# Routed tiles: the bias added by VectorE at the copy-out instead of by a TensorE product

## The chip, the cores and the metric

One core of one Trainium2 chip. The metric is the device time of one execution in microseconds, as the median of several runs. The engines are TensorE (PE in the rows, its weight loads PEld), VectorE (DVE), ScalarE (ACT), GpSimd (POOL) and SyncE (SP, which only issues transfers); a "q" behind a name (ACTq, PEldq) is that engine's own instruction queue with its register instructions and transfers.

## What is computed

64 sequences, each of 197 tokens of an image and 32 of a text, become 128-wide tokens; a gated attention follows, and then a mixture of experts, which the change is about: two shared experts for every token, and eight routed experts of which each token takes its best two.

```python
t = x.reshape(-1, d)
hs = gelu(einsum('td,nfd->ntf', t, sw1) + sb1[:, None, :])
shared = einsum('ntf,ndf->td', hs, sw2) + sb2.sum(axis=0)
probs = softmax(t @ gate_w.T + gate_b)
top_v, top_i = top_k(probs, 2)
cw = zeros_like(probs).at[arange(T)[:, None], top_i].add(top_v)
hr = gelu(einsum('td,efd->etf', t, rw1) + rb1[:, None, :])
oe = einsum('etf,edf->etd', hr, rw2) + rb2[:, None, :]   # rb2: the bias in question
routed = einsum('etd,te->td', oe, cw)
return (shared + routed)
```

Widths: d = 128, f = 512, 8 routed experts, rb2 is 8 x 128 numbers.

## The kernel before

It is written in Bass: every engine has its own program, and semaphores (`x.then_inc(s, 1)`, `wait_ge(s, n)`) join them. The order on an engine is the order in which its program was written.

The first stage embeds and attends, 32 pairs of sequences. Each pair's rows are scattered by GpSimd into slots in device memory, sorted by expert. For 18 of the pairs the shared experts follow ("early"); then come the routed tiles, 122 of 256 token slots each, every tile belonging to one expert; then the shared experts of the other 14 pairs ("late"), in which the routed results are gathered and summed as well.

A tile t passes these steps, each on its own engine:

- SyncE, `load_tile`: reads the tile's first row number (`tile_base`) into a register, with a bounds check (L1568), and issues the load of the transposed tokens `xT_r` (L1573) and of the tags `tags_r`, each slot's weight and destination row (L1574). Eight buffers.
- TensorE, `up`: twelve products 128x256 (L1941 to L1943) in fp16 parts (high x high, high x low, low x high), `up_done` after each half. `down(t-2)` stands behind `up(t)`: a product of `ones` and `b2` that puts the bias into the bank (L1956), then 24 products 128x128 (L1964 to L1966), then `down_done`. Two banks alternate for the down product; `down(t)` waits for `y_ready` of tile t-2.
- ScalarE, `step`: four gelus (L1731) of tile t, then `out_y(t-2)` (L1722), which waits for `down_done`, copies the bank to `y_sb` and scales each row by its weight on the way; it signals `y_ready`.
- VectorE, `step`: `split(t)` makes the fp16 high and low parts of the gelu (L1853, L1855; `hid_ready`), `y_rows(t)` converts the destination rows (L1844).
- GpSimd: two indirect scatters per tile (L1645) of `y_sb` to `y_dram`, after `y_ready`.

The expert of a tile selects columns of the weights at run time (`bass.ds(e, ...)`), so TensorE and ScalarE have register instructions between their products. `b2` is made once: its fp32 row is broken into two fp16 parts, loaded in two partitions of a zeroed space (memset L469), and turned into one fp16 table by GpSimd in four steps (L538 to L544), one for each of the pairs 3 to 6.

Of the kernel before, what the change touches and what calls it, by code (L numbers as in the profile page):

```python
# [23 lines left out]
FP16 = mybir.dt.float16  # L24
# [6 lines left out]
P = 128  # L31
# [36 lines left out]
B2_LO = 32  # L68
B2_COLS = EXPERTS * HID
B2_STEPS = 5  # L70
# [43 lines left out]
def build(nc, xmain, xrest, tokw_main, tokw_rest, txt, tokb, token, pos, emb2, emb3, emb4,  # L114
# [6 lines left out]
    with ExitStack() as keep:  # L121
        def sbuf(name, shape, dt=FP32):
# [14 lines left out]
        b2 = sbuf("b2", [P, B2_COLS], FP16)  # L137
# [6 lines left out]
            nc, keep, bank, acc, w_shared, w_routed, b1, ident, top8, slot_2nd, tag_2nd, region_at, next_at, ones, b2, shared_col, x_cols, row_bufs, slot_1st,  # L144
            xmain, xrest, tokw_main, tokw_rest, txt, tokb, token, pos, emb2, emb3, emb4, w_rel, uv_w, o_w, gamma, beta, g, res,
            gate_w, gate_b, ffn_w, ffn_b1, shared_b2, routed_b2, x2t_dram, x2r_dram, slots_dram)
        experts = experts_and_combine(
            nc, keep, done, bank, acc, w_shared, w_routed, b1, ident, top8, slot_2nd, tag_2nd, region_at, next_at, ones, b2, shared_col, x_cols,
            row_bufs, x2t_dram, x2r_dram, slots_dram, y_dram, out)
# [29 lines left out]
def embed_and_attend(nc, keep, bank, acc, w_shared, w_routed, b1, ident, top8, slot_2nd, tag_2nd, region_at, next_at, ones, b2, shared_col,  # L179
                     x_cols, row_bufs, slot_1st, xmain, xrest, tokw_main, tokw_rest, txt, tokb, token, pos, emb2, emb3, emb4,  # L180
                     w_rel, uv_w, o_w, gamma, beta, g, res, gate_w, gate_b, ffn_w, ffn_b1, shared_b2, routed_b2,
                     x2t_dram, x2r_dram, slots_dram):

    with ExitStack() as ctx:
# [73 lines left out]
        b2_space = acc[:, NCH - 32:NCH, :].rearrange("p c d -> p (c d)")  # L258
        b2_in = b2_space[:, 0:2 * B2_COLS].rearrange("p (h c) -> p h c", h=2)
        b2_low = b2_space[:, 2 * B2_COLS:2 * B2_COLS + B2_COLS // 2].bitcast(FP16)  # L260

# [47 lines left out]
        b2_zeroed, b2_loaded, b2_up = sem("b2_zeroed"), sem("b2_loaded"), sem("b2_up")  # L309
# [54 lines left out]
        def sync(sp, between):  # L364
# [24 lines left out]
            sp.wait_ge(b2_zeroed, 1)  # L389
            for n, row in enumerate((0, B2_LO)):  # L390
                sp.dma_start(b2_in[row:row + 1, n, :], routed_b2[0:1, :]).then_inc(b2_loaded, 16)
# [54 lines left out]
        def gpsimd(pool, between):  # L446
# [22 lines left out]
            pool.memset(b2_space[:, 0:2 * B2_COLS], 0.0).then_inc(b2_zeroed, 1)  # L469
# [60 lines left out]
            def sum_biases(n):  # L530

                if n > 0:
                    pool.wait_ge(b2_up, n)
                if n == 0:
                    pool.wait_ge(b2_loaded, 64)
                    pool.tensor_tensor(shared_col[:, 0:1], shared_col[:, 0:1], shared_col[:, 1:2], ALU.add).then_inc(b2_up, 1)
                elif n == 1:
                    pool.tensor_copy(b2[:, :], b2_in[:, 0, :]).then_inc(b2_up, 1)  # L538
                elif n == 2:
                    pool.tensor_copy(b2_low[:, :], b2_in[:, 1, :]).then_inc(b2_up, 1)  # L540
                elif n == 3:
                    pool.tensor_tensor(b2_low[:, :], b2_in[:, 1, :], b2_low[:, :], ALU.subtract).then_inc(b2_up, 1)
                elif n == 4:
                    pool.tensor_tensor(b2[:, :], b2[:, :], b2_low[:, :], ALU.add).then_inc(b2_up, 1)  # L544
# [19 lines left out]
            def step(i, p, j, q):  # L564
# [25 lines left out]
                if isinstance(i, int) and 2 <= i < 2 + B2_STEPS:  # L590
                    sum_biases(i - 2)
# [831 lines left out]
def experts_and_combine(nc, keep, done, bank, acc, w_shared, w_routed, b1, ident, top8, slot_2nd, tag_2nd, region_at, next_at, ones, b2, shared_col,  # L1423
                        x_cols, row_bufs, x2t_dram, x2r_dram, slots_dram, y_dram, out):
# [3 lines left out]
    with ExitStack() as ctx:  # L1428
# [30 lines left out]
        rows_s = row_bufs  # L1459
        gel_s = gel_all[:, 0:4 * PAIR_SEQ].rearrange("p (j f n) -> p j f n", j=2, f=2)  # L1460
# [23 lines left out]
        y_ready, row_set = sem("y_ready"), sem("row_set")  # L1484
        y_out = [sem(f"y_out{n}") for n in range(Y_TILES)]
# [65 lines left out]
        def sync(sp):  # L1551
# [130 lines left out]
        def scalar(act):  # L1682
# [65 lines left out]

            out_y(TILES - 2, (TILES - 2) % 8)
# [10 lines left out]
            for k in range(LATE_PAIRS):  # L1760
                for f in range(NG):
                    late.gelu(act, k, f)
                    if k == 0 and f == 3:
# [22 lines left out]
        def vector(dve):  # L1786
# [69 lines left out]

            def step(t, s8, four):
                split(t, s8)
# [3 lines left out]

# [221 lines left out]
```

## Time and profile before

| | us |
|---|---|
| median of 3 runs (lowest, highest) | 1396.84 (1389.56, 1409.23) |
| the profiled execution | 1405.18 |
| its span | 1403.5 |
| embedding and attention, early shared experts | 0 to about 783 |
| routed tiles, first and last row table | 788.7 to 1256.4 |
| late shared experts and the sum | about 1263 to 1403 |

Over the whole span TensorE is busy 86%, VectorE 68%, GpSimd 61%, ScalarE 55%. These shares are means over stages that differ: in the tile stage no engine comes near its full time, in the last stage TensorE does. A line of the trace gives the start, the duration, the engine, the source line, what is written from what, and in brackets how long the engine had stood idle before it and which event ended that. "Remote" and "issue" there name no engine: with "issue" the profile shows nothing that the engine waited for.

### The profile page before, as it was taken

To read this page: it belongs to the slowest core of one execution; us is meant where nothing else is said; L and a number is where in the kernel's file an instruction comes from. 1 tells how busy PE (TensorE), PEld (TensorE's weight loads), DVE (VectorE), ACT (ScalarE), POOL (GpSimd) and SP (SyncE) were. 2 spreads that over 40 slices of the span, in tenths; PEclk is the share of its full clock that TensorE was granted. 3 is DMA by queue.
4 is the path that set the end of the run, shared out by engine and by line. 5 is a ranking of instruction groups with operands and counts; after the bars stand their busy time and mean duration, and the time that the engine had idled before them with its cause. 6 is when DMAs were issued, how large, how long until landed. Compare 5 with 4: busy or idle time off the path is not lost.

```text
span 1403.5 us, 31733 instructions
## 1 busy us (share of the span) xinstructions
PE 1207.5 (86%) x9318; PEld 891.0 (63%) x9318; DVE 959.3 (68%) x2483; ACT 776.5 (55%) x1836; POOL 853.6 (61%) x808
## 2 busy tenths in 40 slices
PE   7998988888787788889997987888888888889998
PEld 4776767676666567545543666667766677665555
DVE  5787878887766667899765654545555454558997
ACT  2665556565435445555543555555555555557887
POOL 5446766666665564678876255756556555556664
PEclk9999999999999989999998999999999999999999
DMA  6354545455543432443442333433333232317998
GB/s 185 86 148 135 143 132 139 135 147 143 139 119 100 126 86 76 116 115 105 119 124 58 67 70 63 76 66 67 73 66 72 66 72 64 70 38 152 205 211 164
DMA packets 242871, 152.10 MB, mean 108 GB/s; under 512 B 153852, under 2 KB 221561, under 8 KB 242708
## 3 DMA queue, kind: packets, MB, share of 16 engines
q1 hardware_dynamic: 201684, 102.21, 29.1%
q0 software_dynamic: 36992, 40.97, 13.2%
q10 hardware_dynamic: 4032, 6.88, 1.8%
q8 instruction: 85, 1.39, 0.4%
q14 instruction: 78, 0.64, 0.2%
HBM read 70.74 MB, written 56.32 MB: 91 GB/s over the span
## 4 chain that ended last, share of the span: by engine, by line
PE 30%; POOL 27%; issue 27%; another core or an unknown queue 5%; ACT 4%; DVE 4%; DMA 1%; ACTq 0%; POOLq 0%; SPq 0%; DVEq 0%
POOL slots_dram L515 9%; POOL slots_dram L1634 6%; PE bank L1943 4%; PE bank L1941 3%; PE bank L1942 3%; PE bank L1966 3%; PE bank L1964 3%; POOL rstd L556 3%; PE bank L1965 3%; ACT gel_all L1731 2%; POOL rstd L562 2%; POOL slots_dram L525 2%; POOL emb L485 2%; PE bank L1392 1%
## 5 line engine op out<-in xcount | busy, mean ns | idle before, releaser
L1645 POOL DMA_INDIRECT y_dram<-y_sb,y_row x244 | 283.0, 1160 | 217.1 <-ACT y_sb L1722 156.5
L1853 DVE CAST hid_all<-gel_all 128x1024 f16<-128x1024 f32 x122 | 90.5, 742 | 222.8 <-ACT gel_all L1731 216.8
L1731 ACT ACTIVATE gel_all<-bank,b 128x256 f32<-128x256 f32 x488 | 194.9, 488 | 51.3 <-remote 20.6
L1359 ACT ACTIVATE gel_all<-bank,b 128x458 f32<-128x458 f32 x256 | 154.3, 640 | 102.4 <-PE bank L1353 53.1
L1964 PE MATMUL bank<-w_part_hi,hid_all 128*128 x976 | 183.3, 226 | 11.8 <-issue 11.7
L1966 PE MATMUL bank<-w_part_hi,hid_all 128*128 x976 | 182.3, 227 | 11.8 <-issue 11.7
L1965 PE MATMUL bank<-w_part_lo,hid_all 128*128 x976 | 182.6, 227 | 4.4 <-issue 4.4
L1722 ACT ACTIVATE y_sb<-bank,tags_r 128x128 f32<-128x128 f32 x244 | 77.4, 377 | 168.9 <-remote 158.0
L515 POOL DMA_INDIRECT slots_dram<-row_bufs,slot_1st x128 | 133.5, 1043 | 40.7 <-issue 37.6
L1941 PE MATMUL bank<-xT_r,w_part_hi 128*128 128x256 f16 x488 | 138.0, 283 | 17.8 <-issue 13.8
L1855 DVE TENSOR_TENSOR hid_all<-gel_all,hid_all 128x1024 f16<-128x1024 f32 x122 | 149.5, 1225 | 4.2
L1943 PE MATMUL bank<-xT_r,w_part_lo 128*128 128x256 f16 x488 | 137.2, 281 | 15.3 <-issue 15.2
L1942 PE MATMUL bank<-xT_r,w_part_hi 128*128 128x256 f16 x488 | 137.3, 281 | 14.6 <-issue 13.7
L1370 DVE TENSOR_TENSOR hid_all<-gel_all,hid_all 128x916 f16<-128x916 f32 x128 | 142.4, 1113 | 4.4
L1634 POOL DMA_INDIRECT slots_dram<-row_bufs,slot_2nd x92 | 110.7, 1203 | 32.4 <-issue 27.7
L1368 DVE CAST hid_all<-gel_all 128x916 f16<-128x916 f32 x128 | 89.7, 700 | 50.3 <-ACT gel_all L1359 37.4
L1194 PE MATMUL bank<-kern,v_sb 112*128 112x229 f32 (+1 forms) x512 | 122.5, 386 | 1.3 <-ACT v_sb L975 1.1
L1090 PE MATMUL bank<-xin,tokw 126*128 126x392 f32 (+1 forms) x320 | 116.2, 511 | 1.8 <-DMA xin<-in_xrest 1.3
L1194 PEld LDWEIGHTS bank<-kern,v_sb 112*128 112x128 f32 (+1 forms) x512 | 103.7, 206 | 21.5 <-issue 8.8
L1169 PE MATMUL bank<-xnT,uvw 128*128 128x458 f16 x288 | 74.2, 367 | 43.6 <-ACT v_sb L975 29.9
L1964 PEld LDWEIGHTS bank<-w_part_hi,hid_all 128*128 128x128 f16 x976 | 99.0, 101 | 17.9 <-issue 16.4
L1654 POOL DMA_DIRECT2D scratch<-y_dram x64 | 81.0, 1904 | 45.5 <-DMA scratch<-y_dram 44.5
(189 smaller groups left out, 2936.7 us busy)
## 6 DMA issues: line engine op xcount, KB each, us to landing
xin<-in_xmain SPq DMA_DIRECT2D x32, 771.8 KB
x2r_dram<-row_bufs SPq DMA_DIRECT2D x32, 260.0 KB, 2.6
x2t_dram<-x2T SPq DMA_DIRECT2D x32, 240.0 KB
x_cols<-x2t_dram ACTq DMA_DIRECT2D x28, 240.0 KB
row_bufs<-x2r_dram SPq DMA_DIRECT2D x23, 260.0 KB
stage<-in_ffn_w SPq DMA_DIRECT2D x20, 256.0 KB
xin<-in_xrest SPq DMA_DIRECT2D x32, 128.6 KB
y_dram<-y_sb,y_row POOLq DMA_INDIRECT x244
```

Source lines behind the costliest of these rows:

```text
L515: pool.indirect_dma_start(out=slots_dram, in_=rows_1st[0:m, buf, c, :], in_offset=None, out_offset=bass.IndirectOffsetOnAxis(ap=slot_1st[0 ...
L1194: last = pe.matmul(av_bank[img][:, e * SEQ:(e + 1) * SEQ], v_sb[0:rows, img, c, e * P:(e + 1) * P], kern[0:rows, img, c, :], start=c == 0, ...
L1359: act.activation(self.gel[:, f // 2 % 2, f % 2, :], self.up_dst(k, f), ACT.Gelu, bias=self.b1[:, f:f + 1]).then_inc(self.gel_ready, 1)
L1634: pool.indirect_dma_start(out=slots_dram, in_=rows_s[0:m, b, c, :], in_offset=None, out_offset=bass.IndirectOffsetOnAxis(ap=slot_2nd[0:m, ...
L1645: pool.indirect_dma_start(out=y_dram, in_=y_sb[:, s, c, :], in_offset=None, out_offset=bass.IndirectOffsetOnAxis(ap=y_row[:, s, c:c + 1], ...
L1731: act.activation(gel[:, s8 % 2, f, :], up_bank[s8 % 2][half][:, (f % 2) * TILE:(f % 2 + 1) * TILE], ACT.Gelu, bias=of_expert(b1, SHARED * ...
L1941: pe.matmul(dst, hi, xT[:, s8, 0, :], start=True, stop=False)
L1942: pe.matmul(dst, hi, xT[:, s8, 1, :], start=False, stop=False)
L1943: last = pe.matmul(dst, lo, xT[:, s8, 0, :], start=False, stop=True)
L1964: pe.matmul(part, h_hi, w2_hi, start=False, stop=False)
L1965: pe.matmul(part, h_hi, w2_lo, start=False, stop=False)
L1966: last = pe.matmul(part, h_lo, w2_hi, start=False, stop=f == NF - 1 and c == TILE_CH - 1)
```

## The change

TensorE no longer multiplies the bias in; the first product of a tile starts the bank itself, and waits for `biased` instead of `y_ready`. VectorE gets `add_bias`, which reads the down product from PSUM, adds the fp32 bias of the tile's expert (`b2_rows`, the same 512 KB in every partition together, loaded once into space of `row_bufs` ahead of the tiles) and writes `y_sb`; it stands at the start of VectorE's step t, for tile t-3, ahead of the split of tile t, and brings three register instructions with it. ScalarE's `out_y` waits for `biased` and scales `y_sb` in place, for tile t-3 instead of t-2, behind the gelus of tile t. SyncE reads the first row number without the check. The preparation of `b2` (memset, two casts, two sums on GpSimd, two small loads) goes.

```diff
 def load_tile(t):
-    at = sp.value_load(tile_base[0:1, t:t + 1], min_val=0, max_val=SPARE)
+    at = nc.values_load(tile_base[0:1, t:t + 1], engines=(mybir.EngineType.SP,), min_val=0, max_val=SPARE,
+                        skip_runtime_bounds_check_because="VectorE bounds the starts by SPARE and none is negative")
...
     for b in range(ROWS_BUFS):
         sp.wait_ge(scattered[b], 64 * uses(b, ROWS_BUFS, PAIRS - AGAIN))
+        if b == 1:
+            sp.dma_start(b2_rows, routed_b2).then_inc(b2_in, 16)
...
 def out_y(t, s8):
-    act.wait_ge(down_done, t + 1)
-    if reaches(t, Y_TILES):
-        act.wait_ge(y_out[s8], 2 * TILE_CH * (t - s8))
+    act.wait_ge(biased, t + 1)
     for c in range(TILE_CH):
-        last = act.activation(y_sb[:, s8, c, :], down_bank[s8 % 2][:, c * HID:(c + 1) * HID], ACT.Copy,
-                              scale=tags[:, s8, c, 1:2])
+        last = act.activation(y_sb[:, s8, c, :], y_sb[:, s8, c, :], ACT.Copy, scale=tags[:, s8, c, 1:2])
     last.then_inc(y_ready, 1)
...
     gelu(t, s8, e, 1)
-    if reaches(t, LAG):
-        out_y(t - LAG, (s8 - LAG) % 8)
+    if reaches(t, LAG + 1):
+        out_y(t - LAG - 1, (s8 - LAG - 1) % 8)
...
+def add_bias(t):
+    if t == 0:
+        dve.wait_ge(b2_in, 16)
+    if t % 4 == 0:
+        experts.load(t // 4)
+    e = experts.of(t % 4, P)
+    dve.wait_ge(down_done, t + 1)
+    dve.tensor_tensor(y_sb[:, t % Y_TILES], down_bank[t % 2][:, 0:TILE_CH * HID].rearrange("p (c d) -> p c d", d=HID),
+                      b2_rows[:, bass.ds(e, HID)].rearrange("p (c d) -> p c d", c=1).to_broadcast([P, TILE_CH, HID]),
+                      ALU.add).then_inc(biased, 1)
+
 def step(t, s8, four):
+    if reaches(t, LAG + 1):
+        add_bias(t - LAG - 1)
     split(t, s8)
     y_rows(t, s8)
...
 def down(t, s8, n):
     pe.wait_ge(hid_ready, t + 1)
     if reaches(t, 2):
-        pe.wait_ge(y_ready, t - 1)
+        pe.wait_ge(biased, t - 1)
     dst = down_bank[s8 % 2][:, 0:TILE_CH * HID]
-    pe.matmul(dst.rearrange("p (c d) -> p c d", d=HID), ones[:, :],
-              b2[:, bass.ds(e, HID)].rearrange("p (c d) -> p c d", c=1).to_broadcast([P, TILE_CH, HID]),
-              start=True, stop=False)
...
-            pe.matmul(part, h_hi, w2_hi, start=False, stop=False)
+            pe.matmul(part, h_hi, w2_hi, start=f == 0 and c == 0, stop=False)
```

In the order rows below `rup_done`, `rhid_ready`, `rdown_done`, `rgel_ready` are the tile stage's `up_done`, `hid_ready`, `down_done`, `gel_ready`; ISA rows read or set registers; "bank" is a PSUM bank. ScalarE, one step of the tile stage and the begin of the next, before:

```order
L1731 ACTIVATE gel_all<-bank,b 128x256
L1722 ACTIVATE y_sb<-bank,tags_r 128x128 [waits y_out4,rdown_done]
L1722 ACTIVATE y_sb<-bank,tags_r 128x128
L1731 REGISTER_ALU [waits rhid_ready,rup_done]
L1731 REGISTER_ALU
L1731 ISA
L1731 ACTIVATE gel_all<-bank,b 128x256
```

and the same place in the change, where the gelu has become L1712 and the scaling L1704:

```order
L1712 ACTIVATE gel_all<-bank,b 128x256
L1704 ACTIVATE y_sb<-y_sb,tags_r 128x128 [waits biased]
L1704 ACTIVATE y_sb<-y_sb,tags_r 128x128
L1506 TENSOR_LOAD experts_word
L1506 ISA x2
L1712 REGISTER_ALU [waits rhid_ready,rup_done]
L1712 REGISTER_ALU
L1712 ISA
L1712 ACTIVATE gel_all<-bank,b 128x256
```

The rows behind the gelus keep their place, but the tile they write is one older (t-3), their source is `y_sb`, and what they wait for comes from VectorE (the load of `experts_word` stands there in every fourth step, before and now).

VectorE in the tile stage, before:

```order
L1855 TENSOR_TENSOR hid_all<-gel_all,hid_all 128x1024 [waits rhid_hi]
L1844 CAST y_row<-tags_r 128x2 [waits y_out6,tile_in6]
L1853 CAST hid_all<-gel_all 128x1024 [waits rdown_done,rgel_ready]
L1855 TENSOR_TENSOR hid_all<-gel_all,hid_all 128x1024 [waits rhid_hi]
L1844 CAST y_row<-tags_r 128x2 [waits y_out7,tile_in7]
```

and in the change, with the split at L1835 and L1837, the row table at L1826, and `add_bias` at L1846:

```order
L1835 CAST hid_all<-gel_all 128x1024 [waits rdown_done,rgel_ready]
L1837 TENSOR_TENSOR hid_all<-gel_all,hid_all 128x1024 [waits rhid_hi]
L1826 CAST y_row<-tags_r 128x2 [waits y_out5,tile_in5]
L1846 REGISTER_ALU [waits rdown_done]
L1846 REGISTER_ALU
L1846 ISA
L1846 TENSOR_TENSOR y_sb<-bank,row_bufs 128x256
L1835 CAST hid_all<-gel_all 128x1024 [waits rdown_done,rgel_ready]
```

Between a row table and the next split there are now three register rows, the first with a wait for the down product, and the sum.

TensorE where an up ends and a down begins, before:

```order
L1943 MATMUL bank<-xT_r,w_part_lo 128x256
L1956 REGISTER_ALU [waits y_ready,rhid_ready]
L1956 MATMUL bank<-b,ones 128x256
L1964 REGISTER_ALU
L1964 MATMUL bank<-w_part_hi,hid_all 128x128
```

and in the change, where these lines are L1944 and L1962 to L1964:

```order
L1944 MATMUL bank<-xT_r,w_part_lo 128x256
L1962 REGISTER_ALU [waits biased,rhid_ready]
L1962 MATMUL bank<-w_part_hi,hid_all 128x128
L1963 REGISTER_ALU
L1963 MATMUL bank<-w_part_lo,hid_all 128x128
```

The wide product and one register row are gone, and the wait names the other semaphore.

## Rows read from the trace of the kernel before

**Rows 1.** Windows: start:end, length, busy PE, PEld, DVE, ACT, POOL, clock, DMA; L1844's line

```profile
788.70:1256.40 467.70, 382.98 (x4446) 328.29 (x4447) 246.42 (x366) 252.13 (x718) 275.10 (x238) 0.95 0.32 67
1264.00:1400.00 136.00, 133.61 (x728) 71.48 (x728) 121.66 (x155) 107.98 (x251) 83.91 (x67) 1.00 0.97 187
...
L1844 DVE CAST y_row<-tags_r x122: 159/163/183, 788.7 to 1256.4; 128x2 uint32<-128x2 f32 x122
```

**Rows 2.** Waits, 785 to 1262 us: total us, times, longest us

```profile
DVE hid_all L1853 <- ACT gel_all L1731: 216.8, 78, 5.7
POOL y_dram L1645 <- ACT y_sb L1722: 156.5, 82, 25.4
ACT y_sb L1722 <- remote: 155.5, 49, 5.2
```

**Rows 3.** Timeline of ScalarE: start, us, then engine, line and operation

```profile
811.71 0.62 ACT L1722 ACTIVATE y_sb<-bank,tags_r 128x128 f32<-128x128 f32 x2 [3.82 <-remote]
...
814.48 1.60 ACT L1731 ACTIVATE gel_all<-bank,b 128x256 f32<-128x256 f32 x4
819.62 0.63 ACT L1722 ACTIVATE y_sb<-bank,tags_r 128x128 f32<-128x128 f32 x2 [3.54 <-remote]
```

**Rows 4.** Timeline of GpSimd (first and last of four scatters) and VectorE

```profile
813.19 0.98 POOL L1645 DMA_INDIRECT y_dram<-y_sb,y_row  x1 [2.35 <-ACT y_sb L1722]
...
817.28 1.64 POOL L1645 DMA_INDIRECT y_dram<-y_sb,y_row  x1 [0.31 <-issue]
...
816.85 1.23 DVE L1855 TENSOR_TENSOR hid_all<-gel_all,hid_all 128x1024 f16<-128x1024 f32 x1
```

**Rows 5.** Timeline of TensorE in the same round

```profile
814.00 0.27 PE L1956 MATMUL bank<-b,ones 128*128 x1
...
815.45 0.27 PE L1941 MATMUL bank<-xT_r,w_part_hi 128*128 128x256 f16 x1
...
816.65 0.27 PE L1943 MATMUL bank<-xT_r,w_part_lo 128*128 128x256 f16 x1
...
818.63 0.22 PE L1964 MATMUL bank<-w_part_hi,hid_all 128*128 x1 [1.19 <-issue]
...
819.39 0.22 PE L1966 MATMUL bank<-w_part_hi,hid_all 128*128 x1 [0.49 <-issue]
```

**Rows 6.** Register instructions by line: ns min/median/max, first and last start

```profile
L1956 PEldq ALU_OP  x182: 3/36/710, 789.6 to 1258.3; - x182
...
L1731 ACTq FUSED_REGOPS  x488: 46/46/52, 784.8 to 1252.8; - x163
...
L1568 SPq FUSED_REGOPS  x122: 3/159/722, 765.2 to 1234.0; - x122
```

**Rows 7.** Timelines: GpSimd and ScalarE near 880 us, VectorE and GpSimd near 749 us

```profile
876.57 1.49 POOL L1645 DMA_INDIRECT y_dram<-y_sb,y_row  x1 [3.55 <-ACT y_sb L1722]
...
883.91 0.98 POOL L1645 DMA_INDIRECT y_dram<-y_sb,y_row  x1 [0.30 <-issue]
...
877.64 1.57 ACT L1731 ACTIVATE gel_all<-bank,b 128x256 f32<-128x256 f32 x4
...
880.40 1.63 ACT L1731 ACTIVATE gel_all<-bank,b 128x256 f32<-128x256 f32 x4 [0.26 <-PE bank L1943]
...
748.60 0.68 DVE L1419 TENSOR_TENSOR acc<-acc,bank 128x512 f32<-128x512 f32 x1
...
748.65 0.98 POOL L1634 DMA_INDIRECT slots_dram<-row_bufs,slot_2nd  x1 [0.31 <-issue]
```

**Rows 8.** The nearest forms of the new operations: L1419's line, and ScalarE's scaling in place

```profile
L1419 DVE TENSOR_TENSOR acc<-acc,bank x33: 420/680/687, 609.6 to 1399.2; 128x512 f32<-128x512 f32 x31, 128x256 f32<-128x256 f32 x2
...
1279.86 1.28 ACT L1757 ACTIVATE scratch<-scratch,weight_1st 128x128 f32<-128x128 f32 x4 [1.21 <-DMA scratch<-y_dram]
```

**Rows 9.** GpSimd's early timeline: one cast, one sum, the wait for the hashes

```profile
101.08 1.03 POOL L538 CAST b<-acc 128x1024 f16<-128x1024 f32 x1
...
135.59 2.12 POOL L542 TENSOR_TENSOR acc<-acc 128x1024 f16<-128x1024 f32 x1
...
6.88 0.19 POOL L480 COPY hash_now<-hashes 128x3 uint32<-128x3 uint32 x1 [1.59 <-DVE hashes L643]
```

More of the change, by code:

```diff
@@ L67 @@
 WORDS = -(-TILES // 4)
-B2_LO = 32
-B2_COLS = EXPERTS * HID
-B2_STEPS = 5
+B2_STEPS = 1
 EARLY_PAIRS = 18
@@ L143, in build @@
         attend, done = embed_and_attend(
-            nc, keep, bank, acc, w_shared, w_routed, b1, ident, top8, slot_2nd, tag_2nd, region_at, next_at, ones, b2, shared_col, x_cols, row_bufs, slot_1st,
+            nc, keep, bank, acc, w_shared, w_routed, b1, ident, top8, slot_2nd, tag_2nd, region_at, next_at, ones, shared_col, x_cols, row_bufs, slot_1st,
             xmain, xrest, tokw_main, tokw_rest, txt, tokb, token, pos, emb2, emb3, emb4, w_rel, uv_w, o_w, gamma, beta, g, res,
-            gate_w, gate_b, ffn_w, ffn_b1, shared_b2, routed_b2, x2t_dram, x2r_dram, slots_dram)
+            gate_w, gate_b, ffn_w, ffn_b1, shared_b2, x2t_dram, x2r_dram, slots_dram)
         experts = experts_and_combine(
-            nc, keep, done, bank, acc, w_shared, w_routed, b1, ident, top8, slot_2nd, tag_2nd, region_at, next_at, ones, b2, shared_col, x_cols,
-            row_bufs, x2t_dram, x2r_dram, slots_dram, y_dram, out)
+            nc, keep, done, bank, acc, w_shared, w_routed, b1, ident, top8, slot_2nd, tag_2nd, region_at, next_at, ones, shared_col, x_cols,
+            row_bufs, x2t_dram, x2r_dram, slots_dram, y_dram, routed_b2, out)
         block = keep.enter_context(nc.Block())
@@ L176, in _, with embed_and_attend @@
             experts["tensor"](pe)
-def embed_and_attend(nc, keep, bank, acc, w_shared, w_routed, b1, ident, top8, slot_2nd, tag_2nd, region_at, next_at, ones, b2, shared_col,
+def embed_and_attend(nc, keep, bank, acc, w_shared, w_routed, b1, ident, top8, slot_2nd, tag_2nd, region_at, next_at, ones, shared_col,
                      x_cols, row_bufs, slot_1st, xmain, xrest, tokw_main, tokw_rest, txt, tokb, token, pos, emb2, emb3, emb4,
-                     w_rel, uv_w, o_w, gamma, beta, g, res, gate_w, gate_b, ffn_w, ffn_b1, shared_b2, routed_b2,
+                     w_rel, uv_w, o_w, gamma, beta, g, res, gate_w, gate_b, ffn_w, ffn_b1, shared_b2,
                      x2t_dram, x2r_dram, slots_dram):
@@ L388, in sync @@
             load_w(0)
-            sp.wait_ge(b2_zeroed, 1)
-            for n, row in enumerate((0, B2_LO)):
-                sp.dma_start(b2_in[row:row + 1, n, :], routed_b2[0:1, :]).then_inc(b2_loaded, 16)
             for s in range(SHARED):
@@ L528, in scatter_again, with sum_biases @@
                 ).then_inc(again_out[again_buf(k)], 16)
[L530 to L544, printed above, removed]
+            def sum_biases():
+                pool.wait_ge(b2_loaded, 32)
+                pool.tensor_tensor(shared_col[:, 0:1], shared_col[:, 0:1], shared_col[:, 1:2], ALU.add).then_inc(b2_up, 1)
             def keep_top(b):
@@ L589, in step @@
                     sum_text(j + 2)
-                if isinstance(i, int) and 2 <= i < 2 + B2_STEPS:
-                    sum_biases(i - 2)
+                if i == 2:
+                    sum_biases()
             def end_step(i, j, q):
@@ L1420, in accumulate, with experts_and_combine @@
                           ALU.add).then_inc(self.acc_done, 1)
-def experts_and_combine(nc, keep, done, bank, acc, w_shared, w_routed, b1, ident, top8, slot_2nd, tag_2nd, region_at, next_at, ones, b2, shared_col,
-                        x_cols, row_bufs, x2t_dram, x2r_dram, slots_dram, y_dram, out):
+def experts_and_combine(nc, keep, done, bank, acc, w_shared, w_routed, b1, ident, top8, slot_2nd, tag_2nd, region_at, next_at, ones, shared_col,
+                        x_cols, row_bufs, x2t_dram, x2r_dram, slots_dram, y_dram, routed_b2, out):
     LAG = 2
@@ L1484, in experts_and_combine @@
         y_ready, row_set = sem("y_ready"), sem("row_set")
+        b2_in, biased = sem("b2_in"), sem("biased")
         y_out = [sem(f"y_out{n}") for n in range(Y_TILES)]
@@ L1747, in scalar @@
             tiles(act, step)
+            out_y(TILES - 3, (TILES - 3) % 8)
             out_y(TILES - 2, (TILES - 2) % 8)
@@ L1762, in scalar @@
                     late.gelu(act, k, f)
-                    if k == 0 and f == 3:
+                    if k == 0 and f == 5:
                         out_y(TILES - 1, (TILES - 1) % 8)
@@ L1861, in step @@
                     early.accumulate(dve, EARLY_PAIRS - 1)
+            experts = Experts(dve)
+            dve.wait_ge(tables_up, 3)
             tiles(dve, step)
+            add_bias(TILES - 3)
+            add_bias(TILES - 2)
             def add_y(i):
@@ L1878, in vector @@
                     late.split(dve, k, k % 2, j)
+                    if k == 0 and j == 1:
+                        add_bias(TILES - 1)
                     if k > 1 and j == 1:
@@ L2003, in tensor @@
                 late.up(pe, 0, 0, f)
-            pe.wait_ge(y_ready, TILES)
+            pe.wait_ge(biased, TILES)
             for k in range(1, LATE_PAIRS):
```

8 lines of the change are left out of this document (2 added, 6 removed).

## Prediction

> **What bounds the kernel now.** I read the windows by stage first, then the waits of the routed-tile stage, then the timelines of ScalarE, GpSimd and TensorE in one round of it, and last single lines for prices. The bias work sits in the tile stage. VectorE converts one row table per tile, 122 in all, the first at 788.7 and the last at 1256.4 us: (1256.4 - 788.7) / 121 = 3.865 us a tile [rows 1]. In that stretch no engine is full: TensorE 383 of 468 us, GpSimd 275, ScalarE 252, VectorE 246 [rows 1]. After it, TensorE is busy 133.6 of 136 us [rows 1], so a few us there are paid only if they hit TensorE.
>
> The waits say who waits in the stage [rows 2]: VectorE for the gelu 217 us, GpSimd for the scaled result 157 us, and ScalarE, at its copy of the down product, for "remote" 156 us in 49 waits. "Remote" names no engine; the timelines show what it is. The rows repeat in rounds of two tiles. ScalarE's first copy starts at 811.71 and takes 0.62; GpSimd's first scatter starts at 813.19, that is 0.86 after the copy's end; four scatters run to 817.28 + 1.64 = 818.92; 0.70 later, at 819.62, ScalarE's next copy starts, after 3.54 us of waiting [rows 3, 4]. 0.62 + 0.86 + 5.73 + 0.70 = 7.91 us for two tiles. The product that this copy waited for was a down product that TensorE left at 815.45, where its next tile's first product begins [rows 5]: its end was known over 4 us late. And from 817 on TensorE itself crawls: one product at 818.63, the next of the same kind of group only at 819.39, with 0.49 to 1.19 us of "issue" before them [rows 5]; then it runs freely. Register instructions of TensorE's queue, usually 36 ns, take up to 710 there, those of SyncE's up to 722, while ScalarE's stay at 46 to 52 [rows 6]. So, as this trace shows it, TensorE's progress and its completions are held while GpSimd issues scatters back to back, and come free some 0.7 us after the last one. I call this a silence, and its end the release. The serial loop is: release, copy, scatters, release. TensorE's own work, 814.00 to 815.45 for a down and from there to 816.65 + 0.11 for an up of twelve products, is 2.76 us a tile [rows 5] and doesn't set the pace.
>
> **The change, part by part.**
>
> TensorE's bias product: one of 0.11 us a tile (the up products, as wide as it, are spaced (816.65 - 815.45) / 11 = 0.11) [rows 5], with one register instruction. 122 x 0.11 = 13 us if TensorE paced the stage. It waits inside the loop above, so I count 0; bounds 0 and -13.
>
> VectorE's new sum, 128x256 fp32 from PSUM and one SBUF operand: the same form exists at L1419, whose 128x256 pieces are its minimum, 420 ns [rows 8]. 122 x 0.42 = 51 us of work for an engine that waits 217 us there [rows 2]. It also gets three register instructions a tile, which no row shows on VectorE in this stage: 46 ns each if they go like ScalarE's, up to 710 if they are held like TensorE's [rows 6], so 0.14 to 2.1 us. I take the lower, since ScalarE's queue, also a queue of a computing engine, is never held in 488 instructions; 0.56 us a sum then. Without its idle time as cover it would cost 122 x 0.56 = 68 us.
>
> The sum and the scatters: a scatter that runs alone takes 0.98 us, one that starts under VectorE's split (816.85 to 818.08) 1.64 [rows 4]. If the sum stretched them too, 0.42 us a tile would be added to GpSimd's chain, 51 us over 122 tiles. But the one place where a sum of this form lies over a scatter with no split behind it, 748.60 to 749.28, has that scatter at 0.98 [rows 7]. So I take 0 and leave the 51 to the slower case. The Trainium skill, "SBUF — State Buffer", section "🔬 SBUF: two separate sides", says why: VectorE in a two-port mode, or with two SBUF inputs, holds the port pair that GpSimd shares, and GpSimd cannot write descriptors meanwhile. By that rule the new sum, with one input in PSUM, does not lengthen a scatter, and this one row agrees.
>
> ScalarE scales in place: SBUF to SBUF, as L1757, of which four take 1.28, so a pair 0.64 against 0.62 for the copy [rows 3, 8]; +0.02 us a tile.
>
> The order on ScalarE is what I expect to matter. Before the change the copy of tile t-2 comes after gelu(t) and waits for the down product itself. With it the scaling of t-3 comes after gelu(t), and its sum is ready earlier, so ScalarE passes it and stands at the next gelu when the silence comes. At the release the up product and the down product become known together (before, the gelu follows the copy without a wait of its own). So ScalarE does four gelus, 1.60 us [rows 3], and only then scales the tile that GpSimd wants: 1.60 + 0.64 instead of 0.62 from release to scatter. The sum (0.56) lies beside the gelus. Queued behind those gelus are the scaling and, behind it, both scatters.
>
> The price depends on how many tiles a round then holds. A round of n tiles takes 1.60 + 0.64 + 0.86 + 0.70 + n x 2.87 (5.73 / 2), so 3.80 + 2.87 n; before, 2.18 + 2 x 2.87 = 7.92, 3.96 a tile. With n = 2 it is 4.77 a tile, +99 us over 122; with n = 3 4.14, +22; with n = 4 3.82, -17. Which n? Before, TensorE's completions arrived from 811.71 to about 815.4 (the down that ended there is the first to be answered late), 3.7 us, 2.2 after the first scatter's start. Now the first scatter starts 1.62 us later after a release, so they arrive for 5.3 us, 44% longer: 2 x 1.44 = 2.9 tiles. So 3, now and then 4 where scatters are stretched under the split. Between n = 3 (+22) and 3 and 4 in turn (7 tiles in 27.7 us, 3.96, 0) I take the middle, +11.
>
> SyncE drops the bounds check, 159 ns of register work a tile in the median [rows 6]; it loads tiles ahead and no row has TensorE waiting for a load in this stage, so 0. It adds one load of 512 KB of bias rows ahead of the first tile's loads; the first sum reads them three tiles later, over 10 us at 3.865 a tile: 0.
>
> GpSimd loses two casts of 1.03 and two sums of 2.12 us in the early pairs: 6.3 us [rows 9]; bounds -6 and 0, as I read no chain there; I take -3. The memset at the start is gone, too, but GpSimd stood 1.59 us behind it waiting for VectorE's hashes [rows 9]: 0.
>
> The last tile's result comes a step or two later in the late stage, with TensorE the bound there: 0.
>
> Sum: +11 - 3 = +8 on the profiled execution's 1405.2, so 1413. That execution was 8 us above the median of the runs, 1396.8, so as a median 1405.
>
> **The rivals.**
>
> *The silences thin out (faster).* From 877.64 to 880.40 a tile's gelus follow the last tile's in 2.76 us, TensorE's own pace, although scatters run; the four that start from 876.57 to 883.91 are stretched [rows 7]. If VectorE, busier by 0.56 us a tile, and the later start of scatters keep them apart, this lasts. GpSimd then paces: these four scatters (three lie between the two rows) take 7.34, 3.67 us a tile. TensorE's floor is 2.76 - 0.11 = 2.65. Halfway, 3.16: (3.865 - 3.16) x 122 = -86; at 3.67, -24. Against it: most of the stage has VectorE's work there too, and is silent all the same. Time: 1311 to 1373, around 1340.
>
> *Rounds of two tiles stay (slower).* If a silence starts when GpSimd has issued so many scatters, whatever TensorE did before, n stays 2: +99, 1496; 2 and 3 in turn (5 tiles in 21.95 us, 4.39 a tile) give +52, 1449. For it: the rounds of before are regular. Against it: 44% more free time. It decides from about +30 on, when one round in five has two tiles and the rest three (14 tiles in 59.2 us, 4.23 a tile, +33, less 3). VectorE's register instructions held at 0.7 us each would act on the same place.
>
> *GpSimd's chain paces whatever is ahead of it (nothing changes).* Then only -3 and up to -13 of TensorE's product: 1381 to 1397.
>
> **How the numbers follow.** Silences kept with three or four tiles a round: 0.36, 1389 to 1416. No change: 0.12. Slower rounds: 0.27, most of it 1420 to 1450. Silences thinned: 0.25, 1311 to 1373. Two per cent of 1396.8 is 28 us, about what a measurement of this kernel tells from no change: faster is under 1369, slower over 1425. The thinned case gives 0.23 for faster and 0.02 for same, the slower rounds 0.25 and 0.02, so same is 0.52. Range: 1335 to 1440; it leaves out the lower two fifths of the thinned case (0.1) and the upper third of the slower one (0.08).
>
> **What would show it.** In the changed profile: ScalarE's wait at its scaling no longer "remote", but the wait moved to the gelu (of some 150 us); the first of GpSimd's scatters 3.1 us after a release; six to eight scatters in a run; VectorE's sum at 0.42 us. Wrong if the scatters start within 1.5 us of a release, if ScalarE still waits at the scaling, or if rounds can't be seen at all.

## The result, and the profile after

The changed kernel takes 1420.58 us (median of 10 runs, 1407.59 to 1430.21); the kernel before, measured again beside it, 1403.21 us (10 runs, 1389.56 to 1415.11). The ratio is 1.0134, with a 95% interval of 1.0083 to 1.0185: 1.3% slower, clear of no change and inside the 2% that the prediction called the same. Ratios here and below are worked out from the fast runs alone, so they differ a little from those of the medians. Predicted were 1405, with 1335 to 1440.

The profiled execution took 1426.47 us against 1405.18, its span 1424.7 against 1403.5: 21.2 us more. The lines that answer to [rows 1], the windows and two source lines of the changed kernel (L1826 is the row table, L1962 the first product of a down part):

```profile
784.60:1272.10 487.50, 387.43 (x4322) 328.80 (x4322) 285.46 (x484) 260.72 (x718) 289.69 (x235) 0.88 0.31 65
...
L1826 DVE CAST y_row<-tags_r x122: 159/163/188, 784.6 to 1272.1; 128x2 uint32<-128x2 f32 x122
...
L1962 PE MATMUL bank<-w_part_hi,hid_all x976: 216/219/315, 785.6 to 1282.0; 128*128 x196
```

A tile takes (1272.1 - 784.6) / 121 = 4.029 us, 0.164 more than in [rows 1], 20 us over 122. The down products last until 1282.0, 9.9 us behind the last row table, since another silence falls there (products 0.7 us apart again from 1271.6 to 1273.8); in the kernel before they ended at 1261.2, 4.8 behind it. So the 21.2 us are: first row table 784.6 against 788.7, -4.1; from there to the last down products 497.4 against 472.5, +24.9; from there to the end 142.7 against 142.3, +0.4.

The waits of the stage, to be read against [rows 2] (us in total, times, longest):

```profile
POOL y_dram L1629 <- ACT y_sb L1704: 158.2, 66, 20.9
ACT gel_all L1712 <- remote: 158.0, 30, 8.7
DVE y_sb L1846 <- remote: 103.8, 30, 6.8
DVE hid_all L1835 <- ACT gel_all L1712: 92.5, 70, 3.9
...
ACT y_sb L1704 <- DVE y_sb L1846: 14.9, 18, 8.1
```

ScalarE's wait for a late completion has left the scaling (L1704, 14.9 us, none of it "remote") and stands at the gelu (L1712): 158.0 us in 30 waits. In the kernel before, the copy had 155.5 in 49, and the gelu some as well:

```profile
ACT gel_all L1731 <- remote: 20.6, 11, 3.5
```

VectorE meets the same silences at its sum. One round on ScalarE and GpSimd, against [rows 3, 4]:

```profile
830.46 1.57 ACT L1712 ACTIVATE gel_all<-bank,b 128x256 f32<-128x256 f32 x4 [4.40 <-remote]
831.90 0.70 ACT L1704 ACTIVATE y_sb<-y_sb,tags_r 128x128 f32<-128x128 f32 x2
...
847.41 1.57 ACT L1712 ACTIVATE gel_all<-bank,b 128x256 f32<-128x256 f32 x4 [6.41 <-remote]
```

```profile
833.44 1.43 POOL L1629 DMA_INDIRECT y_dram<-y_sb,y_row  x1 [3.78 <-ACT y_sb L1704]
835.92 1.57 POOL L1629 DMA_INDIRECT y_dram<-y_sb,y_row  x1 [1.06 <-ACT y_sb L1704]
...
844.87 0.98 POOL L1629 DMA_INDIRECT y_dram<-y_sb,y_row  x1 [0.31 <-issue]
```

The round lasts 847.41 - 830.46 = 16.95 us and holds four tiles, 4.24 each: 2.98 us from the release to the first scatter (four gelus and a scaling ahead of it), 12.41 for eight scatters (833.44 to 845.85), 1.56 from their end to the next release. TensorE in that round: the last product of the up that the gelu at 847.41 waits for, and then products that had to wait for "issue":

```profile
841.62 0.27 PE L1944 MATMUL bank<-xT_r,w_part_lo 128*128 128x256 f16 x1
...
843.41 0.22 PE L1962 MATMUL bank<-w_part_hi,hid_all 128*128 x1 [0.70 <-issue]
844.15 0.22 PE L1963 MATMUL bank<-w_part_lo,hid_all 128*128 x1 [0.52 <-issue]
844.87 0.22 PE L1964 MATMUL bank<-w_part_hi,hid_all 128*128 x1 [0.50 <-issue]
845.58 0.22 PE L1962 MATMUL bank<-w_part_hi,hid_all 128*128 x1 [0.49 <-issue]
```

The up had left TensorE before 842, so ScalarE learned of its end over 5 us late. From 843.4 on the products that wait for "issue" start 0.72 us apart ([rows 5]: 0.76), until 847; then TensorE runs freely. What comes right behind a release can be read at the begin of the round, in a window and in the first products of two ups and of the downs behind them:

```profile
830.60:834.00 3.40, 3.40 (x24) 2.60 (x22) 2.13 (x4) 3.07 (x9) 0.56 (x1) 0.50 0.02 5
...
830.88 0.41 PE L1942 MATMUL bank<-xT_r,w_part_hi 128*128 128x256 f16 x1
833.43 0.31 PE L1962 MATMUL bank<-w_part_hi,hid_all 128*128 x1
...
835.05 0.27 PE L1942 MATMUL bank<-xT_r,w_part_hi 128*128 128x256 f16 x1
836.37 0.22 PE L1962 MATMUL bank<-w_part_hi,hid_all 128*128 x1
```

From 830.6 to 834.0 the granted clock is 0.50, the lower of TensorE's two levels (1.2 GHz), and the first up takes 2.55 us (830.88 to 833.43); at the full 2.4 GHz the next takes 1.32. The new operations, from VectorE's and ScalarE's lines:

```profile
L1846 DVEq ALU_OP  x244: 45/45/57, 788.8 to 1284.1; - x122
L1846 DVEq FUSED_REGOPS  x122: 46/46/46, 789.0 to 1284.2; - x122
L1846 DVE TENSOR_TENSOR y_sb<-bank,row_bufs x122: 409/418/425, 789.1 to 1285.1; 128x256 f32<-128x256 f32 x122
...
L1704 ACT ACTIVATE y_sb<-y_sb,tags_r x244: 384/402/419, 789.6 to 1285.8; 128x128 f32<-128x128 f32 x122
```

### The profile page after: what moved, and what is told of

Read it like the earlier page. It is cut to its first block, busy times and chain, and to the rows that moved or that the text cites. A ratio compares the mean times of both kernels' runs of the same rounds, so it can differ in the third digit from the quotient of the medians.

```text
span 1424.7 us, 31583 instructions
## 1 busy us (share of the span) xinstructions
PE 1213.1 (85%) x9196; PEld 892.3 (63%) x9196; DVE 994.8 (70%) x2605; ACT 785.2 (55%) x1836; POOL 865.7 (61%) x803
## 4 chain that ended last, share of the span: by engine, by line
PE 32%; issue 29%; POOL 28%; DVE 3%; ACT 3%; DMA 2%; another core or an unknown queue 1%; SPq 0%; POOLq 0%; ACTq 0%; DVEq 0%
POOL slots_dram L505 8%; POOL slots_dram L1618 6%; PE bank L1962 4%; PE bank L1963 4%; PE bank L1942 4%; PE bank L1964 4%; PE bank L1944 4%; PE bank L1943 4%; POOL rstd L535 3%; POOL slots_dram L515 2%; POOL rstd L541 2%; POOL emb L475 2%; DMA scratch<-y_dram 1%; POOL w_part_lo L495 1%
## 5 line engine op out<-in xcount | busy, mean ns | idle before, releaser
L1629 POOL DMA_INDIRECT y_dram<-y_sb,y_row x244 | 301.0, 1233 | 218.8 <-ACT y_sb L1704 158.2
L1712 ACT ACTIVATE gel_all<-bank,b 128x256 f32<-128x256 f32 x488 | 193.8, 474 | 218.3 <-remote 158.0
L1962 PE MATMUL bank<-w_part_hi,hid_all 128*128 x976 | 190.8, 231 | 34.4 <-issue 31.3
L1963 PE MATMUL bank<-w_part_lo,hid_all 128*128 x976 | 190.2, 231 | 28.3 <-issue 28.0
L1964 PE MATMUL bank<-w_part_hi,hid_all 128*128 x976 | 190.2, 231 | 15.8 <-issue 15.4
L1835 DVE CAST hid_all<-gel_all 128x1024 f16<-128x1024 f32 x122 | 87.8, 720 | 105.8 <-ACT gel_all L1712 98.4
L1837 DVE TENSOR_TENSOR hid_all<-gel_all,hid_all 128x1024 f16<-128x1024 f32 x122 | 149.5, 1225 | 4.2
L1942 PE MATMUL bank<-xT_r,w_part_hi 128*128 128x256 f16 x488 | 142.0, 291 | 9.7 <-issue 6.0
L1944 PE MATMUL bank<-xT_r,w_part_lo 128*128 128x256 f16 x488 | 141.1, 289 | 7.8 <-issue 7.8
L1943 PE MATMUL bank<-xT_r,w_part_hi 128*128 128x256 f16 x488 | 141.6, 290 | 6.8 <-issue 6.2
L1963 PEld LDWEIGHTS bank<-w_part_lo,hid_all 128*128 128x128 f16 x976 | 101.1, 104 | 44.6 <-issue 42.5
L1962 PEld LDWEIGHTS bank<-w_part_hi,hid_all 128*128 128x128 f16 x976 | 101.6, 104 | 41.9 <-issue 38.9
L1846 DVE TENSOR_TENSOR y_sb<-bank,row_bufs 128x256 f32<-128x256 f32 x122 | 51.0, 418 | 104.8 <-remote 103.8
L1964 PEld LDWEIGHTS bank<-w_part_hi,hid_all 128*128 128x128 f16 x976 | 101.6, 104 | 20.9 <-issue 20.9
```

Source lines behind the costliest of these rows:

```text
L1629: pool.indirect_dma_start(out=y_dram, in_=y_sb[:, s, c, :], in_offset=None, out_offset=bass.IndirectOffsetOnAxis(ap=y_row[:, s, c:c + 1], ...
L1712: act.activation(gel[:, s8 % 2, f, :], up_bank[s8 % 2][half][:, (f % 2) * TILE:(f % 2 + 1) * TILE], ACT.Gelu, bias=of_expert(b1, SHARED * ...
L1942: pe.matmul(dst, hi, xT[:, s8, 0, :], start=True, stop=False)
L1943: pe.matmul(dst, hi, xT[:, s8, 1, :], start=False, stop=False)
L1944: last = pe.matmul(dst, lo, xT[:, s8, 0, :], start=False, stop=True)
L1962: pe.matmul(part, h_hi, w2_hi, start=f == 0 and c == 0, stop=False)
```

## The experiments

The kernel before took 1403 us beside the first four runs (the two distances on ScalarE alone and the first two with a memset) and 1379 to 1381 beside the other eight, so ratios to the kernel before, as measured beside each run, are compared, and where an expectation names a time it is taken as a ratio too.

**Whose cost is it: the order on ScalarE, or the sum?** First the order alone, in each kernel. In the changed kernel ScalarE goes back to two tiles' distance:

```diff
-                if reaches(t, LAG + 1):
-                    out_y(t - LAG - 1, (s8 - LAG - 1) % 8)
+                if reaches(t, LAG):
+                    out_y(t - LAG, (s8 - LAG) % 8)
```

> The changed kernel with one thing undone: ScalarE scales tile t-2 behind the gelus of tile t, as it did before, instead of t-3. VectorE still adds the bias. Theory (the order on ScalarE costs the time): the first scatter starts again about 1.5 to 2.0 us after a release, rounds hold 2 to 3 tiles instead of about 4, and most of the 17 us comes back: 1398 to 1408. Rival (the new sum on VectorE, and the longer way from the bank to the scatter, cost it): stays at 1416 to 1424.

Measured: 1495.6, ratio 1.0664 (1.0596 to 1.0732), neither of the two. ScalarE and VectorE of this run:

```profile
904.74 1.54 ACT L1712 ACTIVATE gel_all<-bank,b 128x256 f32<-128x256 f32 x4
908.86 0.69 ACT L1704 ACTIVATE y_sb<-y_sb,tags_r 128x128 f32<-128x128 f32 x2 [2.57 <-DVE y_sb L1845]
909.46 1.54 ACT L1712 ACTIVATE gel_all<-bank,b 128x256 f32<-128x256 f32 x4
```

```profile
906.32 0.84 DVE L1834 CAST hid_all<-gel_all 128x1024 f16<-128x1024 f32 x1 [2.21 <-ACT gel_all L1712]
907.19 1.23 DVE L1836 TENSOR_TENSOR hid_all<-gel_all,hid_all 128x1024 f16<-128x1024 f32 x1
908.34 0.16 DVE L1825 CAST y_row<-tags_r 128x2 uint32<-128x2 f32 x1
908.40 0.42 DVE L1845 TENSOR_TENSOR y_sb<-bank,row_bufs 128x256 f32<-128x256 f32 x1
```

On VectorE the sum of tile t-2 stands behind the split of tile t, which needs the gelus of tile t; ScalarE waits for the sum before the next gelus. The two engines take turns: gelus, split, sum, scaling, 909.46 - 904.74 = 4.72 us a tile, and both the product and the scatter have time to spare. The run shows one thing more. GpSimd issues its scatters two at a time here, 1.28 us apart as before, and then stands idle for some 2.4 us; among the waits of this stage none is for "remote", and TensorE's register instructions are never stretched (below in this run, and the same place in the changed kernel; ns min/median/max):

```profile
910.38 0.98 POOL L1629 DMA_INDIRECT y_dram<-y_sb,y_row  x1 [2.38 <-ACT y_sb L1704]
911.66 1.05 POOL L1629 DMA_INDIRECT y_dram<-y_sb,y_row  x1 [0.30 <-issue]
...
L1961 PEldq ALU_OP  x548: 32/32/36, 776.2 to 1346.8; - x183
```

```profile
L1962 PEldq ALU_OP  x548: 4/32/713, 785.5 to 1280.5; - x183
```

So two close scatters with such a pause behind them make no silence here. As to the order, the third tile of distance is not only a cost: with the sum where it stands it keeps ScalarE and VectorE apart. Therefore the distance was undone on both engines, with the sum ahead of the split (besides the edit above):

```diff
-                if reaches(t, LAG + 1):
-                    add_bias(t - LAG - 1)
+                if reaches(t, LAG):
+                    add_bias(t - LAG)
                 split(t, s8)
```

> The changed kernel with the distance of two tiles on both engines: VectorE adds the bias of tile t-2 ahead of the split of tile t, and ScalarE scales tile t-2 behind the gelus of tile t. (With ScalarE alone put back, 1496, the sum stood behind the split and the two engines waited for each other in turn, 4.71 us a tile.) Theory (what a release has to pass before the next scatter starts, times the number of releases): release to scatter is that of before plus the sum, 1.48 + 0.5 to 0.6; some 50 releases: 20 to 30 us more than before in the tile stage, 4 less in the early pairs, 1415 to 1430. Rival (only the gelus ahead of the scaling cost anything): the time of before or less, 1388 to 1403.

Measured: 1390.7 against 1379.2, ratio 1.0074 (1.0031 to 1.0116). That is 11 us more than before, under what my theory gave and over the rival's. Against the changed kernel's 1.0134 (1.0083 to 1.0185) the intervals overlap: what the third tile costs within the changed kernel, and how much of the 11 us is the sum, is not settled by this pair. The order alone, in the kernel before, is clearer:

```diff
-                if reaches(t, LAG):
-                    out_y(t - LAG, (s8 - LAG) % 8)
+                if reaches(t, LAG + 1):
+                    out_y(t - LAG - 1, (s8 - LAG - 1) % 8)
```

> The kernel before with one thing changed: ScalarE copies and scales tile t-3 behind the gelus of tile t instead of t-2. The bias product stays, VectorE adds nothing. Theory (order on ScalarE): 15 to 30 us slower than before, 1418 to 1433, with rounds of about four tiles and ScalarE's long wait at the gelu. Rival (the sum costs it): within 6 us of before.

Measured: 1433.4, ratio 1.0198 (1.013 to 1.0266), 28 us by the ratio, as the theory had it. ScalarE's wait has moved as in the changed kernel, with no sum in the program:

```profile
ACT gel_all L1731 <- remote: 166.8, 42, 6.6
```

The same holds round by round. Counting a release wherever ScalarE starts after more than 1.9 us of idleness, the median time from it to GpSimd's next scatter is 1.46 us in the kernel before, 2.98 in the changed one, 2.91 in this run; the row tables between two releases are 2.2, 3.7 and 3.0 in the mean.

**What the product and the sum are worth.** The bias product was taken out of the kernel before (`start=f == 0 and c == 0` on the first product, the `ones` product gone; the routed experts' bias is then missing from the result), once alone and once with the copy at three tiles' distance.

> The kernel before without TensorE's bias product, nothing put in its place: the bias of the routed experts is left out of the result. Prediction: the product is covered by the waits of the round, 0 (within 6 us of before), and the rounds stay as they are, 1.46 us from release to scatter. If TensorE paces the stage: 13 us less, ratio 0.990. If fewer instructions in TensorE's queue change the silences: more than that, either way.

Measured: 1374.0 against 1380.7, ratio 0.9968 (0.9929 to 1.0006). No change is inside the interval, 13 us (0.9906) outside: at most 10 of the product's 13 us (0.0071 x 1380.7) were on the path. ScalarE's waits are as they were, 162.3 us in 53:

```profile
ACT y_sb L1722 <- remote: 162.3, 53, 4.0
```

> The kernel before with ScalarE's copy at three tiles' distance (as in the run with that alone, 1433) and without the bias product of TensorE; nobody adds the bias of the routed experts, that part of the computation is left out. Against the changed kernel it lacks only the sum on VectorE, the scaling in place and SyncE's check. If the product costs what it takes (0.11 us a tile), 13 us less than with it: 1418 to 1423, the time of the changed kernel, and the sum costs nothing. If TensorE's product is covered by waits: 1430 to 1436, and the 13 us between that and the changed kernel came from elsewhere.

Measured: 1402.8, ratio 1.0184 (1.0106 to 1.0262), against 1.0198 with the product. The product again shows no gain that can be measured, though this interval alone would leave room for its 13 us. The changed kernel, which has the sum and the scaling in place on top, is at 1.0134: at three tiles' distance a single sum costs nothing that these runs could see. A second one does:

```diff
                 dve.wait_ge(down_done, t + 1)
+                if t > 0:
+                    dve.wait_ge(twice, t)
+                dve.tensor_tensor(row_bufs[:, 3, 0:2, 0:HID], down_bank[t % 2]..., b2_rows..., ALU.add).then_inc(twice, 1)
                 dve.tensor_tensor(y_sb[:, t % Y_TILES], ...
```

> The changed kernel with VectorE's sum made twice per tile (the first one into unused space), 0.42 us more work a tile, 51 us in all. Hidden, as in the prediction (VectorE waits for the gelu or for the down product anyway, and at a release the sum lies beside four gelus): 1415 to 1427. On the path at each release only: about 30 x 0.42 = 13 us more. Paid in full: 1470.

Measured: 1416.6 against 1379.2, ratio 1.0277 (1.0189 to 1.0364), 1.4% or 20 us over the changed kernel (by the two intervals some 6 to 34 us). "Hidden" was wrong here. The 13 us expected at the releases would fit the size, but not the trace: from a release to the next scatter it is 2.98 us in the median, as in the changed kernel. What grew is the number of releases, 42 instead of 31, with 2.8 tiles a round instead of 3.7. Why the rounds are shorter was not found. The scatters were not stretched by it, though: their mean here is 1.117 us, with twice the sums, against 1.233 in the changed kernel.

```profile
L1629 POOL DMA_INDIRECT y_dram<-y_sb,y_row x244 | 272.6, 1117 | 260.7 <-ACT y_sb L1704 195.6
```

By the Trainium skill, "SBUF — State Buffer", section "🔬 SBUF: two separate sides", a VectorE operation holds the port pair against GpSimd in a two-port mode or with two SBUF inputs (these only against a GpSimd operation that reads SBUF); the sum has one, the other comes from PSUM, and this trace agrees. So does the changed kernel's. A scatter that starts under the sum, with no split beside it, takes 0.98 us there, as one alone:

```profile
854.76 0.98 POOL L1629 DMA_INDIRECT y_dram<-y_sb,y_row  x1 [0.31 <-issue]
...
854.56 0.42 DVE L1846 TENSOR_TENSOR y_sb<-bank,row_bufs 128x256 f32<-128x256 f32 x1 [0.88 <-remote]
```

All seven scatters of that trace that have a sum beside them and no other work of VectorE take 0.98.

**Do close scatters make the silences?** GpSimd was given more to do, behind each of its 244 scatters:

```diff
                         bounds_check=2 * TOKENS - 1, oob_is_err=False).then_inc(y_out[s], 16)
+                    if t + c > 0:
+                        pool.wait_ge(idled, TILE_CH * t + c)
+                    pool.memset(row_bufs[:, 3, 0:2, :], 0.0).then_inc(idled, 1)
```

> The kernel before with GpSimd slowed on purpose: a memset of 128x260 fp32 of unused space (about 0.3 us) behind each of the 244 scatters, 73 us more work for GpSimd. If the silences come from scatters that follow each other too closely (1.28 us apart in the tile stage), they thin out and the kernel gets faster though GpSimd does more: 1300 to 1385. If GpSimd's chain itself paces the rounds, it gets slower by 2 x 0.3 us a tile: 1460 to 1480. No change would say that neither sets the pace.

Measured: 1371.6 against 1402.7, ratio 0.9782 (0.9705 to 0.9858): 31 us faster with 94 us more work for the engine. GpSimd's line of the stage and ScalarE's waits, then two scatters:

```profile
L1652 POOL MEMSET row_bufs<- 128x260 f32 x244 | 93.7, 384 | 0.1
```

```profile
ACT y_sb L1726 <- remote: 77.9, 30, 5.8
...
ACT gel_all L1735 <- remote: 24.6, 17, 2.9
```

```profile
906.86 0.98 POOL L1646 DMA_INDIRECT y_dram<-y_sb,y_row  x1 [0.17 <-issue]
907.84 0.33 POOL L1652 MEMSET row_bufs<- 128x260 f32 x1
908.34 1.23 POOL L1646 DMA_INDIRECT y_dram<-y_sb,y_row  x1 [0.17 <-issue]
```

Scatters that follow each other at once now stand 1.48 us apart instead of 1.28 (0.98 and 0.30 in [rows 7]), and ScalarE's wait for late completions at the copy is half of [rows 2]; with the gelu's it is 102.5 us instead of 176.1.

> The changed kernel with the same memset behind each scatter. Silences from close scatters: faster than the changed kernel, and then the order on ScalarE no longer matters, so about the time of the kernel before with the same memset, within 10 us. GpSimd's chain paces: 1480 to 1500.

Measured: 1377.6, ratio 0.9806 (0.974 to 0.9872), 6 us above the kernel before with the same memset and within its interval. With the silences thinned, the change makes no difference that these runs could measure (the intervals are some 10 us to either side). The third kernel with it, two tiles' distance on both engines:

> Distance of two tiles on both engines, with the 0.33 us memset behind each scatter. If pacing removes most of what the order costs, as in the two paced runs (1372 for the kernel before, 1378 for the changed one), 1365 to 1380, with scatters again about 1.77 us apart in the mean. If the shorter way from the product to the scatter counts as well: under 1365. If the serial loop of VectorE and ScalarE comes back: over 1450.

Measured: 1365.6 against 1379.2, ratio 0.9864 (0.9781 to 0.9948). The time lies in the expected 1365 to 1380, but these were meant against 1403; as ratios they are 0.973 to 0.984, a little under what was measured, though its interval reaches into them. The kernel is no better than the other two.

Then the size of the memset, in the kernel before, for all tiles but the last 16 (`if t < TILES - 16`), since with it everywhere the stage behind the tiles had grown from 142 to 158 us.

> The kernel before with a memset of 128x130 fp32 (about 0.2 us) behind each scatter, for all tiles but the last 16 (with the memset in all of them the stage behind the tiles grew from 142 to 158 us, as GpSimd came late to the gathering). Scatters stand at least about 1.5 us apart, which is close to what they take in the rounds at most. Silences from scatters that are too close: some are left; the tile stage at 3.55 to 3.75 us a tile, ratio to before 0.965 to 0.985. If it is GpSimd's work that counts and not the distance: ratio 1.0 to 1.03.

> The same with 128x260 (0.33 us), all tiles but the last 16. The tile stage as in the run with the memset everywhere, 3.54 us a tile, and the stage behind it back to about 145 us: 10 us less than there, ratio to before 0.965 to 0.975, the best of these. If the late stage stays at 158, the last tiles' backlog was not its cause, ratio 0.978.

> The same with 128x520 (about 0.6 us): scatters at least 1.9 us apart. The silences should be gone (ScalarE's waits of over 2 us for something remote fall from about 50 to under 10), but now GpSimd's own chain paces the stage: 2 x (1.26 + 0.34 + 0.6) = 4.4 us a tile at the means of the 0.33 us run, 3.9 at the least: ratio 1.0 to 1.045. If silences have nothing to do with the distance, ScalarE's waits stay and the time grows all the same.

| memset | median | ratio | ScalarE's "remote" waits at the copy, us (times) | at the gelu |
|---|---|---|---|---|
| none | 1380.7 | 1 | 155.5 (49) | 20.6 (11) |
| 128x130 | 1359.7 | 0.9866 (0.9822 to 0.9909) | 86.5 (33) | 36.1 (18) |
| 128x260 | 1350.6 | 0.9779 (0.9707 to 0.9851) | 76.5 (30) | 27.7 (19) |
| 128x520 | 1385.8 | 1.0034 (0.9992 to 1.0077) | 19.1 (9) | 2.2 (2) |

The waits of the first line are those of [rows 2], from the profiled execution of 1405 us. The rows behind the others:

```profile
ACT y_sb L1727 <- remote: 86.5, 33, 7.9
ACT gel_all L1736 <- remote: 36.1, 18, 5.6
```

```profile
ACT y_sb L1727 <- remote: 76.5, 30, 6.7
...
ACT gel_all L1736 <- remote: 27.7, 19, 3.0
```

```profile
DVE y_row L1849 <- DMA y_dram<-y_sb,y_row: 173.7, 94, 4.6
...
ACT y_sb L1727 <- remote: 19.1, 9, 2.9
...
ACT gel_all L1736 <- remote: 2.2, 2, 1.8
```

The farther apart the scatters, the fewer the silences, though the two smaller memsets differ little; at 128x520 they are nearly gone, and the wait that took their place is VectorE's for the scatters themselves (173.7 us). Two expectations were off: 0.9866 is just outside the 0.965 to 0.985 said for 128x130, and at 128x520 a tile takes 3.74 us ((1231.9 - 779.7) / 121, from the first and the last row table), less than the 3.9 at the least. In between lies the best kernel of this study: the kernel before with the 128x260 memset, 2.2% faster than before (interval 1.5 to 2.9%), and so faster than both. The last 16 tiles without memset brought the late stage back (from the last down product to the end 142.8 us in its trace), yet the ratio is that of the run with the memset everywhere; the 10 us expected of it are no larger than the interval, so that stays open.

## Why the prediction was right, and where it was off

The forecast was no change within 2%, at 1405 with a range of 1335 to 1440. The measured 1420.6 lies above its likeliest case (1389 to 1416), at the lower edge of the slower one (most of it 1420 to 1450).

- *What bounds the kernel: right.* Spacing the scatters made the kernel 2% faster while GpSimd did more, so it is not the amount of GpSimd's work that sets the pace; the loop of release, copy, scatters, release is what the stage lives on.
- *The order on ScalarE: right, with its price from release to scatter.* Predicted 3.10 us, measured 2.98. ScalarE's wait moved to the gelu, 158 us where "some 150" was said. The order alone cost 2.0% in the kernel before. What the prediction missed is the other side of it: with the sum behind the split, two tiles' distance would have cost 6.6%.
- *The length of a round: the term that was mis-sized.* I put +11 us on the stage, from 3 to 4 tiles a round at 3.80 + 2.87 n. It became +20 by the row tables and +25 to the last down product. The rounds hold more tiles than the 3 taken (30 waits for 122 tiles, or 3.7 by the row tables), which by my formula should have made them cheap: 15.28 us for four, or at 3.7 tiles 3.90 a tile, 8 us less over the stage than its 3.96 for rounds of two. That the sum still came near is partly luck: I took too few tiles a round and too low a price for each round. The round shown takes 16.95: eight scatters need 12.41 instead of 11.48, with a 1.06 us wait among them and the first ones stretched under VectorE's work (mean of all 1.233 us, before 1.160), and the release comes 1.56 us after the last scatter, not 0.70; its median over the rounds is 1.44 against 0.77. I had taken the delay behind the scatters as fixed; in the changed kernel it grows with the chain of scatters, 0.81 us in the median behind up to six of them and 1.71 behind seven and more.
- *TensorE's own pace in the catching up: a term that the prediction did not have.* It took the products at their full speed throughout. In the round shown the first up behind the release runs at half clock and takes 2.55 us instead of 1.32, and over the tile stage the granted clock is 0.88 in the mean, before 0.95. What that costs was not measured: no run changes the clock alone. It is not what decides alone, as the memset made the kernel before faster at a clock of 0.94 in its tile stage.
- *The product at 0: right within its bounds;* 0.9968 without it, and all of its 13 us excluded.
- *The sum hidden: right for one sum at three tiles' distance, as far as these runs can see* (418 ns, as L1419 had it), register instructions at 45 to 46 ns, as taken. The cover is thin: a second sum cost 20 us, although VectorE waits for 104 us at the sum and 93 at the split.
- *Scaling in place +0.02 us a tile:* a pair takes 0.70 instead of 0.62, +0.08, more than taken, but on the way from release to scatter it counts once.
- *GpSimd's early work at -3, the late stage at 0:* the first row table came 4.1 us earlier, the rest behind the tiles 0.4 later. The -4.1 is not proven to be the change: in the kernel before with the memset, whose early program is the same and beside which the kernel before took 1403 us as well, the first row table came 8 us earlier than there (780.5 against 788.7).
- *The rivals.* Silences thinned did not happen through this change; it took a memset. Rounds of two tiles did not stay the rule: 3.7 in the mean, from two to seven. What dropping SyncE's check and loading the bias rows are worth, both taken at 0, no run shows by itself.

## What to carry to other kernels

When an engine waits for something "remote" and the work that it waited for had long ended in the trace, look at what another engine issues in that time; here three lines that put idle work between GpSimd's scatters gained more than the whole change moved. In a kernel whose stage is such a loop, count what lies between the release and the next start on the engine that feeds the loop, and how many items a round holds, before counting busy time: 0.11 us a tile less on TensorE gave nothing that could be measured, 1.5 us more behind a release cost 1 to 2%. Moving a step one item later can be both a cost and a cure, so undo it on all engines that it joins, not on one.

## What was not expected of the hardware

A GpSimd that does 94 us more finishes the program 31 us earlier, with scatters 1.48 instead of 1.28 us apart. Two scatters 1.28 us apart, with a pause behind them, do no such harm: in the run with ScalarE alone at two tiles' distance nothing waits for "remote" in the tile stage. In the silences TensorE's products start some 0.72 us apart, and its register instructions and those of SyncE stretch to 0.7 us, while VectorE's new ones never took over 57 ns and ScalarE's never over 52, though they run in the same rounds [rows 6]. What TensorE and GpSimd share there was not shown; only the distance of the scatters was varied and, in that one run, how many follow each other. TensorE's granted clock over the tile stage has a mean of 0.88 of its full 2.4 GHz, against 0.95 in [rows 1]; in the round shown it is at the lower level right behind a silence, in which TensorE had crawled. In the run without silences it is 1.00, although TensorE is busy for only 365 of 570 us there:

```profile
775.30:1345.50 570.20, 364.76 (x4343) 298.55 (x4344) 294.45 (x484) 260.18 (x718) 246.73 (x238) 1.00 0.26 56
```
